# Outer products in halves behind the output step, decayed C ahead of the second norm, tail copies in pairs

**Profile.** One profiled execution on the slowest core, in us unless ns is written; L12 is line 12 of the kernel. 1 busy time (PEld: TensorE's weight loads), 2 busy tenths in 40 slices (PEclk: granted clock), 3 DMA queues, 4 the chain that ended last, 5 costly groups with the idle time before them and its releaser, 6 DMA issues. The chain is left out here.

```text
span 1226.5 us, 22366 instructions
## 1 busy us (share of the span) xinstructions
PE 1053.3 (86%) x7476; PEld 927.3 (76%) x7476; DVE 897.0 (73%) x2370; ACT 582.9 (48%) x1325; POOL 356.1 (29%) x258
## 2 busy tenths in 40 slices
PE   5799999999999999999999999999998563596840
PEld 4788888898989888888888888888897453474520
DVE  7786969696969686968787787878696658485530
ACT  5644545454545454545455455454553223284530
POOL 2312121212130303030303030312213014777763
PEclk9899999999999999999999999999999685598775
DMA  8000110110110101010101020201010201499875
GB/s 260 35 2 35 36 35 36 36 36 35 36 36 36 52 19 53 19 65 6 65 7 70 1 70 2 69 18 53 1 53 1 98 34 35 126 220 198 163 100 65
DMA packets 42911, 70.98 MB, mean 58 GB/s; under 512 B 7866, under 2 KB 14778, under 8 KB 42786
## 3 DMA queue, kind: packets, MB, share of 16 engines
q1 hardware_dynamic: 33490, 48.17, 11.7%
q0 software_dynamic: 9312, 21.44, 9.4%
HBM read 42.20 MB, written 28.44 MB: 58 GB/s over the span
## 5 line engine op out<-in xcount | busy, mean ns | idle before, releaser
L384 PE MATMUL bank<-uL,WH 128*128 128x256 f32 x1088 | 323.2, 297 | 6.6 <-ACT XC L695 5.5
L384 PE MATMUL bank<-uH,WL 128*128 128x256 f32 x1088 | 308.5, 284 | 0.0
L384 PE MATMUL bank<-uH,WH 128*128 128x256 f32 x1088 | 307.9, 283 | 0.0
L384 PEld LDWEIGHTS bank<-uL,WH 128*128 128x128 f32 x1088 | 206.9, 190 | 21.4 <-ACT XC L695 7.2
L384 PEld LDWEIGHTS bank<-uH,WL 128*128 128x128 f32 x1088 | 207.4, 191 | 1.4
L384 PEld LDWEIGHTS bank<-uH,WH 128*128 128x128 f32 x1088 | 207.1, 190 | 0.0
L994 DVE SCALAR_TENSOR_TENSOR XC<-RAW,CW,XC 128x256 f32<-128x256 f32 x384 | 169.4, 510 | 0.0
L353 POOL TENSOR_TENSOR XC<-XC 128x512 f32<-128x512 f32 x48 | 62.1, 1295 | 219.6 <-ACT XC L742 218.1
L687 ACT COPY RAW<-bank 128x256 f32<-128x256 f32 x144 | 54.0, 375 | 149.2 <-DVE XC L994 102.6
L565 PE MATMUL bank<-OL,GH 128*128 128x512 f32 x256 | 104.2, 407 | 15.9 <-DVE GL L1125 15.9
L344 POOL COPY S<-SN 128x512 f32<-128x512 f32 x16 | 10.0, 625 | 360.3 <-PE bank L542 360.3
(11 more groups left out here) (227 smaller groups left out, 2225.8 us busy)
## 6 DMA issues: line engine op xcount, KB each, us to landing
U<-u SPq DMA_DIRECT2D x16, 512.0 KB, 3.7
X<-u SPq DMA_DIRECT2D x16, 512.0 KB, 3.8
out<-X SPq DMA_DIRECT2D x16, 512.0 KB, 2.8
normed<-XN SPq DMA_DIRECT2D x16, 512.0 KB, 2.8
W<-w SPq DMA_DIRECT2D x12, 256.0 KB, 3.8
W<-w SPq DMA_DIRECT2D x24, 128.0 KB, 4.2
XC<-w_in SPq DMA_DIRECT2D x2, 512.0 KB, 5.7
XD<-w_in SPq DMA_DIRECT2D x2, 512.0 KB, 7.4
```

Of the source, the lines that this page charges most:

```text
L384: mm = nc.tensor.matmul(out, w[:, c, wcols], x[:, c, ucols], start=k == 0, stop=k == 3 * DC - 1)
```

**Old kernel.**

| what | value |
|---|---|
| time, median of 3 (lowest, highest) | 1227.39 us (1226.6, 1228.8) |
| the profiled execution: its time, its span | 1228.33 us, 1226.5 us |
| busy over the span: PE, PEld, DVE, ACT, POOL | 1053.3, 927.3, 897.0, 582.9, 356.1 us |
| 60 to 950 us: PE, DVE, ACT, POOL busy of 890 us | 857.31, 703.29, 448.54, 192.51 us |
| 60 to 950 us: granted TensorE clock | 1.00 |
| 950 to 1226 us: PE busy of 276 us | 157.17 us |

**Task.**

```python
zxbcdt = layernorm(x) @ W_in.T                      # z, xBC, dt
dt = softplus(dt + dt_bias)
xBC = silu(depthwise_conv4(xBC) + b_conv)           # x: 8 heads of 128; B, C: 64 states
A_dt = -exp(A_log) * dt
L[l, s] = exp(sum_{s < d <= l} A_dt[d])             # per head, within a chunk
Y_diag = (C B^T * L) @ (x * dt)
Y_off  = exp(cumsum(A_dt)) * C @ state              # state carried from chunk to chunk
g = (Y_diag + Y_off + x * D) * silu(z)
x = x + (g * rsqrt(mean(g * g) + eps) * norm_w) @ W_out.T
x = x + experts(layernorm(x))                       # top 2 of 12, with a capacity
```

**Modification.** The outer products are written in four groups of four heads: q = 0 to AH and AL, q = 1 to GH and GL, which are free between two output projections. All four groups wait for the output step of the block before and not for the segment sums of their own block. VectorE's `c_decay` stands ahead of the second norm's statistics, and `low_part(m, c, 1)` ahead of `soft_b`. TensorE and ScalarE have some calls in another order. The ring RAW is numbered so that the two chunks of a pair lie side by side, and their tails are copied by one instruction.

```diff
--- before.py
+++ after.py
@@ -231,14 +231,14 @@
         def known(n):
             return isinstance(n, int)
 
-        def last(n):
-            return known(n) and n == BLOCKS - 1
-
-        def terms(n, q):
-
-            if last(n) and q == 1:
-                return [flat(x).rearrange("p (h l) -> p h l", h=HEADS) for x in (uH, uL)]
-            return AH[:, :, :], AL[:, :, :]
+        def slot(c):
+            return (c - 1) % RING
+
+        def terms(q, half):
+
+            if q == 1:
+                return [flat(x[half]).rearrange("p (h l) -> p h l", h=4) for x in (GH, GL)]
+            return [x[:, half * 4:half * 4 + 4, :] for x in (AH, AL)]
 
 
         PR, SC, LS, HOT = (flat(XC[0])[:, k * NT * EXPERTS:(k + 1) * NT * EXPERTS].rearrange("p (t e) -> p t e", e=EXPERTS) for k in range(4))
@@ -253,6 +253,7 @@
             return x.rearrange("p (s t) e -> p s t e", s=BATCH)[:, :, s, :]
 
         CHAIN = (6, 5, 6)
+        CONV = 3 + (NX - 1) // 2 * 5
 
         @block.sync
         def _(sp):
@@ -326,16 +327,15 @@
 
             def step(n, b):
                 pool.wait_ge(v_dt, (n + 1) * 2)
+                at(pool, v_out, n * 2)
                 for q in range(Q):
-                    if last(n) and q == 1:
-                        pool.wait_ge(p_piece, BLOCKS * NC)
-                    elif not (known(n) and n == 0 and q == 0):
-                        pool.wait_ge(p_seg, (n * Q + q) * 2)
-                    for part, src in zip(terms(n, q), (A1H[b], A1L[b])):
-                        pool.tensor_tensor(
-                            part,
-                            src[:, q * HEADS:(q + 1) * HEADS].bitcast(F32).rearrange("p (h o) -> p h o", o=1).to_broadcast([P, HEADS, P]),
-                            up.rearrange("p (o l) -> p o l", o=1).to_broadcast([P, HEADS, P]), ALU.mult).then_inc(g_a, 1)
+                    at(pool, (p_seg, p_out)[q], n * 4)
+                    for half in range(2):
+                        for part, src in zip(terms(q, half), (A1H[b], A1L[b])):
+                            pool.tensor_tensor(
+                                part,
+                                src[:, q * HEADS + half * 4:q * HEADS + half * 4 + 4].bitcast(F32).rearrange("p (h o) -> p h o", o=1).to_broadcast([P, 4, P]),
+                                up.rearrange("p (o l) -> p o l", o=1).to_broadcast([P, 4, P]), ALU.mult).then_inc(g_a, 1)
             def keep(n, b):
 
                 pool.wait_ge(v_s, n * 8 + 8)
@@ -494,12 +494,12 @@
             def seg(n, s):
 
                 q, half = s // 2, s % 2
-                pe.wait_ge(g_a, n * 2 * Q + 2 * q + 2)
+                pe.wait_ge(g_a, n * 8 + 2 * s + 2)
                 if s < 2:
                     pe.wait_ge(v_ece, n + 1)
                 else:
                     pe.wait_ge(v_m, n * 4 + s - 1)
-                high, low = (x[:, half * 4:half * 4 + 4, :].rearrange("p h l -> p (h l)") for x in terms(n, q))
+                high, low = (x.rearrange("p h l -> p (h l)") for x in terms(q, half))
                 nc.tensor.matmul(LB[half][:, :], lowR[:, :], high, start=True, stop=False)
                 nc.tensor.matmul(LB[half][:, :], lowR[:, :], low, start=False, stop=True).then_inc(p_seg, 1)
 
@@ -596,15 +596,15 @@
                 pieces(4)
                 if back:
                     states(m, 0)
+                pieces(5)
                 if end and front:
                     gate_turn(n - 2)
-                pieces(5)
-                if end and front:
-                    gates(n - 2)
                 if back:
                     states(m, 1)
                     seg(m, 2)
                     seg(m, 3)
+                if end and front:
+                    gates(n - 2)
                 pieces(6)
                 pieces(7, 8)
                 if back:
@@ -621,9 +621,10 @@
                     project(m, 1)
                 if end and not front:
                     gate_turn(n - 2)
+                gate_pieces(6)
                 if front:
                     x_turn(n, b, 1)
-                gate_pieces(6, 7)
+                gate_pieces(7)
                 if front and more:
                     u_turn(n + 1)
                 if back:
@@ -684,7 +685,7 @@
                     act.wait_ge(v_conv, n * NX + c - RING + 1)
                 elif not (known(n) and n == 0):
                     act.wait_ge(v_conv, n * NX)
-                nc.scalar.copy(RAW[:, c % RING, 3:3 + BT], src).then_inc(a_raw, 1)
+                nc.scalar.copy(RAW[:, slot(c), 3:3 + BT], src).then_inc(a_raw, 1)
                 dst = BC[:, :] if c == 0 else XC[b][:, c - 1, :]
                 if c == 0:
                     at(act, p_cb, n)
@@ -779,19 +780,16 @@
                     steps(n)
                 if back:
                     suffix(m)
-                evacs(0)
+                evacs(0, 1)
                 if front:
                     soft(n, 0)
                 if back and front and more:
                     root(0, n + 1)
-                evacs(1)
+                evacs(2, 3)
+                if front:
+                    soft(n, 1)
                 if end and front:
                     root(2, n - 2)
-                evacs(2)
-                if front:
-                    soft(n, 1)
-                evacs(3)
-                if end and front:
                     norm2(n - 2)
                 if back:
                     decay(m, 0)
@@ -971,27 +969,26 @@
                 nc.vector.scalar_tensor_tensor(A1[b][:, :].rearrange("p (q h) -> p q h", q=Q), DT[b][:, :].rearrange("p (q h) -> p q h", q=Q), -1.0,
                                                AN[:, :].rearrange("p (o h) -> p o h", o=1).to_broadcast([P, Q, HEADS]), ALU.mult, ALU.mult).then_inc(v_tap, 1)
                 tap(n, 12)
-                at(dve, g_a, (n - 1) * 2 * Q)
+                at(dve, g_a, (n - 1) * 8)
                 nc.vector.tensor_copy(A1H[b][:, :], A1[b][:, :]).then_inc(v_dt, 1)
                 dve.wait_ge(v_dt, n * 2 + 1)
                 nc.vector.tensor_tensor(A1L[b][:, :], A1[b][:, :], A1H[b][:, :].bitcast(F32), ALU.subtract).then_inc(v_dt, 1)
 
             def conv(n, b, cs):
 
-                for c in cs:
-                    dve.wait_ge(a_raw, n * NX + c + 1)
-                    nc.vector.tensor_copy(RAW[:, c % RING, 0:3], TAIL[b][:, c, :]).then_inc(v_ct, 1)
-                for c in cs:
-                    dve.wait_ge(v_ct, n * 27 + conv_at(c, 1))
-                    nc.vector.tensor_copy(TAIL[b][:, c, :], RAW[:, c % RING, BT:BT + 3])
+                cc, ss = slice(cs[0], cs[-1] + 1), slice(slot(cs[0]), slot(cs[0]) + len(cs))
+                dve.wait_ge(a_raw, n * NX + cs[-1] + 1)
+                nc.vector.tensor_copy(RAW[:, ss, 0:3], TAIL[b][:, cc, :]).then_inc(v_ct, 1)
+                dve.wait_ge(v_ct, n * CONV + conv_at(cs[0], 1))
+                nc.vector.tensor_copy(TAIL[b][:, cc, :], RAW[:, ss, BT:BT + 3])
                 for k in (2, 1, 0):
                     for c in cs:
                         dst = BC[:, :] if c == 0 else XC[b][:, c - 1, :]
                         if k == 2:
                             dve.wait_ge(a_piece, n * NC + c + 1)
                         else:
-                            dve.wait_ge(v_ct, n * 27 + conv_at(c, 3 - k))
-                        op = nc.vector.scalar_tensor_tensor(dst, RAW[:, c % RING, k:k + BT], CW[:, c, k:k + 1], dst, ALU.mult, ALU.add)
+                            dve.wait_ge(v_ct, n * CONV + conv_at(c, 3 - k))
+                        op = nc.vector.scalar_tensor_tensor(dst, RAW[:, slot(c), k:k + BT], CW[:, c, k:k + 1], dst, ALU.mult, ALU.add)
                         op.then_inc(v_conv if k == 0 else v_ct, 1)
 
             def conv_at(c, stage):
@@ -999,7 +996,7 @@
                 if c == 0:
                     return stage
                 pair, k = (c - 1) // 2, (c - 1) % 2
-                return 3 + pair * 6 + 2 * (stage - 1) + k + 1
+                return 3 + pair * 5 + (1 if stage == 1 else 2 * stage - 2 + k)
 
             def x_steps(n, b, q):
 
@@ -1167,6 +1164,8 @@
                     norm1_stats(n + 1)
                 if front:
                     soft_a(n, b)
+                if back:
+                    c_decay(m, c)
                 if end and front:
                     norm2_stats(n - 2)
                     norm2_moments(n - 2)
@@ -1174,8 +1173,6 @@
                     soft_w(n)
                 if back and front and more:
                     norm1(n + 1)
-                if back:
-                    c_decay(m, c)
                 if end and front:
                     norm2(n - 2)
                 if back:
@@ -1228,10 +1225,10 @@
                 if back:
                     gated(m, c, 2)
                     gated(m, c, 3)
+                if back:
+                    low_part(m, c, 1)
                 if front and back:
                     soft_b(n, b)
-                if back:
-                    low_part(m, c, 1)
                 if front:
```

**Outcome.** The edit hardly moved the run time (+0.22%).

| | before | changed |
|---|---|---|
| median of 17 runs | 1227.62 us (1226.6 to 1230.02) | 1229.62 us (1228.05 to 1235.17) |
| ratio, 95% interval | | 1.0022 (1.0013 to 1.0032) |
| span of the profiled execution | 1226.5 us | 1227.4 us |
| busy: PE, DVE, ACT, POOL | 1053.3, 897.0, 582.9, 356.1 us | 1057.8, 866.5, 582.4, 373.5 us |
| 14 steps of the block loop | 830.97 us | 840.29 us |

The account below looks back on a forecast made before the run. The prediction took TensorE to set the pace in the block loop, with only its own waits to be won. 1227.4 - 31 - 4 + 3 gave about 1195.5 us; it predicted 1196 us, between 1188 and 1211.

Parts of the forecast that it names:

- Two waits of TensorE go, 31.1 us: Block loop: output projection's 16 waits for GL (15.9 us) and segment sums' 14 for ECE (15.2 us) both vanish.
- a remainder of 3 us in all: Block loop: 3 us of waiting stays for the segment sums L503 and for x_turn and u_turn, which have little slack.
- ECE comes 1.3 us earlier, since the decayed C is put ahead of one of two layer norms: Block shown, VectorE: ECE, ending at 484.30 us, would come near 483.0 us, just when the pieces before L503 end.
- About 8 us of GpSimd work falls on VectorE's small operations, three of them stand ahead of ECE, about 1 us each: Running products, statistics and norms meet about 8 us of GpSimd work; three or so small operations may wait about 1 us each.
- TensorE runs at full granted clock: Block loop, 60 to 950 us: TensorE is busy 857.31 of 890 us at full granted clock; only its waits can be won.
- About 4 us come back in the last step: Last block, way to the final output: stalls leave four small VectorE steps in a row, perhaps 4 us gained.
- The joined tail copies change nothing: VectorE: eight copies of about 0.1 us a block saved, worth nothing because VectorE isn't the bound.
- The terms for the gain: Whole kernel: 31 us from TensorE's two waits in the loop and 4 us on the way through the last block.

**Why the prediction was wrong.**

The main cause: the change takes two waits of TensorE away and puts one as long in their place, with a lower clock behind it. The state products need BD, the decayed B. BD stayed behind the second norm's statistics and both norm refinements on VectorE, and GpSimd's outer products now hold up small operations on that way. TensorE waits 31.7 us for BD in 14 steps, where it had waited 0. With BD (and the small mask behind it) moved ahead of the second norm on VectorE, nothing else changed, the kernel took 1195.8 us instead of 1229.6. That move takes away BD's late place and some of the stalls together; the stalls alone are weighed below.

The prediction step by step:

- *Two waits of TensorE go, 31.1 us.* Right as far as it goes: 15.9 us for GL fell to nothing, 15.2 us for ECE to 1.6 us, which is the last step's. The step that failed is the next one, *a remainder of 3 us in all*: what remained was 31.7 us for BD and about 13 us for the clock. It followed the two products that were late and asked of others only whether the turns of x and u had slack. The state products behind the segment sums were not looked at, although the trace before had it in two rows: TensorE came to them 0.7 us after BD was ready, having stood 1.1 us for ECE just before. Whoever takes 1.1 us from a wait must find at least 1.1 us of slack at each hand-over behind it. Counted from the start of the refinement that stands ahead of the output step, TensorE came to the state products 1.5 us earlier than before, and BD came 1.4 us later: it gained 1.1 us from the free refinement and lost 2.5 us on the way from the output step.
- *ECE comes 1.3 us earlier, since the decayed C is put ahead of one of two layer norms.* It came 2.2 to 2.7 us earlier in 13 of the 14 steps, counted in the same way: the change puts it ahead of the refinements of both norms and of the statistics of one. So ECE was ready 1.0 to 1.4 us before TensorE needed it (in one step at 481.24 for 482.66 us).
- *About 8 us of GpSimd work falls on VectorE's small operations, three of them stand ahead of ECE, about 1 us each.* The mechanism was right and its price counted up to the wrong place. In 8 of the 14 steps two such operations were held up much ahead of ECE, by 0.8 and 0.7 us, and one between ECE and BD, by 0.9 us; in 5 one was held up ahead of ECE, by 0.7 us, and two behind it, by 0.6 and 0.9 us; in the last, two of the stalls were shorter. From the cast behind the output step to the start of BD, VectorE took 10.2 to 10.3 us in the 13 instead of 7.6 to 7.7 (in one step 486.18 - 475.90 against 485.08 - 477.35 us). In the 8 steps these stalls and one of 0.07 us are all of the 2.5 us that BD lost; in the 5 they are 2.3 of it, and 0.3 us is a wait for TensorE. As BD was 2.3 us late, it would have come just in time without them; that is an estimate from these rows, for no run takes all of them away. With half of the products left out, and every order of calls the same, the wait for BD fell from 2.3 to about 1.35 us a step and the kernel took 1201.4 us. The same is stated in the Trainium skill, GPSIMD Engine Reference, section Specifications: GpSimd's way to SBUF is shared with VectorE, with contention for VectorE instructions that read two inputs from SBUF or run in a mode with two ports. The trace agrees for the operations of 128x2 and 128x16 on SBUF (0.17 us alone, up to 1.8 us beside a product), though the rows do not tell in which mode those with one input ran, and operations that read a PSUM bank beside a product kept their 0.64 to 0.69 us.
- *TensorE runs at full granted clock.* It was taken to stay so, and it didn't. After the idle 2.3 us the granted clock fell to 0.50, 1.2 GHz, in 8 of 14 steps; such a step takes 60.8 us and one with the same wait and no drop 59.2 us, so the clock costs 8 times 1.6, some 13 us. In each of the kernels with waits of at most 1.5 us in the loop (before, BD moved, GL alone, half of the products) it stayed at 1.00. The Trainium skill, TensorE: Matmul & The Clock Gate, section What's actually happening, has 1.2 GHz as the state after idleness and 2.4 GHz as that of a busy array. By that rule, the trace agrees: the engine was idle ahead of each fall. What parts the 8 steps from the 5 with the same wait stays open.
- *About 4 us come back in the last step.* Right: it fell from 57.20 to 52.84 us, since the refinement ahead of the output is no longer held up by products.
- *The joined tail copies change nothing.* VectorE's busy time fell by about 30 us with the whole change (897.0 to 866.5 us) and the kernel didn't get faster, but the joined copies were never run alone, so that they are worth nothing is not shown.

The sum of the 14 steps by the traces: 27.7 us of the old waits out, 31.7 us for BD in, 12.8 us for the clock in. Together that is 16.8 us more; the measured difference is 9.3 us. That leaves 7.5 us, half a microsecond a step, gained elsewhere. The other orders of calls are a candidate; no run isolates it. Outside of these steps: 3.7 us less up to the first copy of the state, 4.4 us less in the last step, 0.4 us less behind it. Together 9.3 - 3.7 - 4.4 - 0.4 = 0.8 us more, as the spans have it within rounding, 1226.5 and 1227.4 us.

The terms for the gain were sized well, but for a kernel that this change was not: with BD moved ahead of the second norm, the 14 steps are 27.0 us shorter than in the kernel before (804.0 against 831.0 us) and the last step 5.4 us.

The parts of the change alone tell the same. The outer products alone, put into the kernel before, made it 1260.7 us: ECE then stands behind the stalls, and TensorE waits 2.7 to 3.6 us for it. The new orders with the old outer products took 1280.7 us, for then a pair of products falls right on the refinement ahead of BD, the wait is 4.4 us a step, and the clock falls in every step. Only GL ahead of the softplus chain was good by itself, 1217.9 us, and there a third of the 15.9 us came back at the turn of x, which then waited for XD on VectorE.

**What to carry to other kernels.**

When a wait of the engine that sets the pace is to go, list every later hand-over to it in the same step with its slack in the trace, and count on what remains after the smallest. A GpSimd tensor operation can hold up a small VectorE operation on SBUF for its whole length, so put it beside VectorE operations that read PSUM, and keep small ones on the critical path out of its reach. One wait of 2.3 us on TensorE cost up to 1.6 us more through the clock, while with two of 1.1 us the clock stayed at 1.00. And look at more than one step of a loop: here two kinds of step take turns, and an estimate from one of them was wrong for the other (0.8 us of wait expected, 1.3 to 1.5 measured with half of the products left out).

**What was not expected of the hardware.**

- An idle time of 2.2 to 2.4 us was followed by the lower clock in 8 steps and not in 5 others. With 4.4 us a step the clock fell in every step; with the products alone, waits of 2.7 to 3.6 us left the clock at 1.00 in 6 of 13 steps.
- Whether an operation is held up is decided within hundredths of a microsecond. In the loop of the changed kernel the product of ECP and its high part took 0.41 us in the 5 steps in which it started at most 0.01 us ahead of GpSimd's first product or together with it, and 1.1 to 1.3 us in the 9 in which it started 0.06 to 0.20 us behind it.
- A held operation ends with the product that it meets. In the loop of the changed kernel every held operation of 128x2 or 128x16 ended within 0.05 us of the end of a product of GpSimd: one from 478.65 us ended at 479.55, the product from 478.48 us at 479.51.
- The batch norm statistics (0.64 us each) and the reads of PSUM banks ran beside the products at their usual length.
